# A graph layer's degree count: one-hots from VectorE alone, or with sign functions from ScalarE

**Profile.** How to read it: one execution, slowest core, us unless ns; L and a number is a source line. 1 busy time by engine, 2 the same in 40 slices (tenths; PEclk the granted TensorE clock), 3 DMA queues, 4 the chain that set the end, 5 groups by cost and what they waited for, 6 DMA issues and landing times.

```text
span 612.7 us, 15633 instructions
## 1 busy us (share of the span) xinstructions
PE 538.7 (88%) x4415; PEld 510.1 (83%) x4416; DVE 485.1 (79%) x1220; ACT 353.7 (58%) x788; POOL 323.8 (53%) x302
## 2 busy tenths in 40 slices
PE   3999974999998677989989989999999999999960
PEld 3999972777776577989989989999999998999960
DVE  5999997677778778778778878878888887887830
ACT  0060000565655564867767868777787787787730
POOL 6000010007777775788885664665464665565644
PEclk9999999999999568999989999999999999999995
DMA  3990008314774473666555544545555454454432
GB/s 64 289 353 2 0 1 243 116 64 170 235 241 156 149 240 86 149 144 133 122 92 84 93 74 79 92 71 95 77 89 83 69 98 74 73 98 71 76 44 35
DMA packets 58649, 69.26 MB, mean 113 GB/s; under 512 B 12931, under 2 KB 44877, under 8 KB 58494
## 3 DMA queue, kind: packets, MB, share of 16 engines
q0 software_dynamic: 21312, 27.65, 25.5%
q1 hardware_dynamic: 37310, 41.31, 24.0%
HBM read 32.05 MB, written 36.87 MB: 112 GB/s over the span
## 4 chain that ended last, share of the span: by engine, by line
PE 42%; DMA 16%; DVE 15%; issue 13%; POOL 7%; DVEq 2%; ACT 2%; POOLq 1%; ACTq 0%; SPq 0%
DMA out_dram<-arena,y_row 14%; PE bank L996 12%; POOL out_dram L486 5%; PE bank L1038 4%; PE bank L1106 4%; PE bank L1108 4%; PE bank L1107 4%; PE bank L1123 2%; PE bank L1124 2%; PE bank L1122 2%; PE bank L1056 2%; PE bank L1093 2%; DVE stats L847 1%; DVE arena L845 1%; DVE htl L907 1%
## 5 line engine op out<-in xcount | busy, mean ns | idle before, releaser
L486 POOL DMA_INDIRECT out_dram<-arena,y_row x112 | 194.3, 1735 | 35.2 <-issue 34.0
L575 ACT ACTIVATE hbuf<-bank,b1cur 128x256 f32<-128x256 f32 x224 | 99.7, 472 | 87.1 <-PE bank L1108 87.0
L1106 PE MATMUL bank<-xth,w1cur 128*128 128x256 f32 x448 | 131.8, 294 | 19.6 <-DVE xtl L896 19.2
L459 POOL DMA_INDIRECT routed<-arena,dest x98 | 101.7, 1038 | 76.8 <-DVE dest L778 47.2
L1122 PE MATMUL bank<-w2h,hth 128*128 x448 | 130.2, 291 | 0.0
L1108 PE MATMUL bank<-xth,w1cur 128*128 128x256 f32 x448 | 128.7, 287 | 0.0
L1107 PE MATMUL bank<-xtl,w1cur 128*128 128x256 f32 x448 | 128.7, 287 | 0.0
L1123 PE MATMUL bank<-w2l,hth 128*128 x448 | 125.9, 281 | 0.0
L1124 PE MATMUL bank<-w2h,htl 128*128 x448 | 125.8, 281 | 0.0
L1106 PEld LDWEIGHTS bank<-xth,w1cur 128*128 128x128 f32 x448 | 87.6, 196 | 24.9 <-issue 20.3
L1107 PEld LDWEIGHTS bank<-xtl,w1cur 128*128 128x128 f32 x448 | 87.9, 196 | 0.0
(11 more groups left out here) (179 smaller groups left out, 871.1 us busy)
## 6 DMA issues: line engine op xcount, KB each, us to landing
xg<-routed SPq DMA_DIRECT2D x56, 259.0 KB
arena<-in_x_dram SPq DMA_DIRECT2D x6, 896.0 KB, 7.2
w2l<-in_L_ffn_W_dram SPq DMA_DIRECT2D x1, 4096.0 KB, 18.7
w1r<-in_L_ffn_W_dram SPq DMA_DIRECT2D x2, 2048.0 KB, 20.8
out_dram<-arena SPq DMA_DIRECT2D x7, 512.0 KB, 3.4
routed<-pad_rows SPq DMA_DIRECT2D x9, 259.0 KB, 4.3
out_dram<-arena SPq DMA_DIRECT2D x6, 384.0 KB, 2.6
out_dram<-arena,y_row POOLq DMA_INDIRECT x112, 4.2
```

Of the source, the lines that this page charges most:

```text
L459: pool.indirect_dma_start(out=routed[:, :], out_offset=bass.IndirectOffsetOnAxis(dest[0:rows, g % RINGS, k, j:j + 1], 0), in_=ring[g % RIN ...
L486: pool.indirect_dma_start(out=out[:, :], out_offset=bass.IndirectOffsetOnAxis(y_row[:, q, h:h + 1], 0), in_=ybuf[:, q % 2, h, :], in_offse ...
L575: act.activation(hbuf[:, b, m, :], bank[2 + 2 * b + m // 2][:, (m % 2) * TILE:(m % 2 + 1) * TILE], ACT.Gelu, bias=b1cur[:, b, m:m + 1]).th ...
L1106: pe.matmul(o, w1cur[:, b, 0, cols], xth[:, b, k, :], start=(k == 0), stop=False)
```

**Old kernel.**

| What | Value |
|---|---|
| Time, median of 3 runs | 618.25 us (616.58 to 618.61) |
| The profiled execution's own time | 614.76 us |
| Its span in the profile | 612.7 us |
| TensorE matmul (PE) busy | 538.7 us, 88% |
| VectorE (DVE) busy | 485.1 us, 79% |
| ScalarE (ACT) busy | 353.7 us, 58% |
| GpSimd (POOL) busy | 323.8 us, 53% |
| Count: first matmul starts, VectorE reads the counts | 10.60 us, 88.03 us |
| w1: two loads | 2048 KB each |

**Task.**

```python
deg = zeros(num_nodes).at[dst].add(1.0)
degree_cent = deg / (num_nodes - 1)
betweenness = degree_cent * noise * 0.1 + degree_cent
closeness = 1.0 / (degree_cent + 1e-08)
eigenvector = sqrt(degree_cent)
feats = concat([c[:, None] * W_c + b_c for each of the four])      # 4 x 64 columns
x = x + relu(feats @ W1 + b1) @ W2 + b2
...
xn = layernorm(layernorm(x)) * gamma + beta
# top 2 of 8 experts by xn @ Wr + br, weights by softmax
x = x + sum_e w[:, e] * (gelu(xn @ W1[e] + b1[e]) @ W2[e] + b2[e])
```

**Patch.** For 24 chunks the count is as before. For the other 26 VectorE makes only the high one-hot. ScalarE makes in advance, for all columns of these chunks, the 64 functions sign(2*low - 2j + 1), one instruction for each j over 256 columns (16 chunks, written into the space of w2h) or 160 columns (10 chunks, into that of w1r). TensorE sums them in a second bank; differences of neighbouring columns of that sum, halved, give counts. One-hots now lie contiguous for each column, in place of interleaved by four; the broadcast operands hold each value twice. The weights of a product are 128 columns wide in place of 98 (the 30 beyond are other one-hots or zeros, and their rows are not read). The rounding of w2 waits for the first 36 chunks, and the loads of w1 stand behind the x loads and wait for the end of the count.

```diff
-QUAD = 4
+PAIR = 2
+STEPS_A, STEPS_B = 16, 10
+PLAIN_A, PLAIN_B = 20, 4
...
-        oh_hi = hist(4 * HI * OH_TILES // 2).bitcast(BF16).rearrange("p (b q j t) -> p b q j t", b=4, j=HI, t=QUAD)
+        OH_HI = OH_TILES * HI + P - HI
+        oh_hi = hist(4 * OH_HI // 2).bitcast(BF16).rearrange("p (b n) -> p b n", b=4)
         at_dst = used[0]
-        oh_lo = hist(4 * LO * OH_TILES // 2).bitcast(BF16).rearrange("p (b q j t) -> p b q j t", b=4, j=LO, t=QUAD)
-        num_hi = hist(HI * QUAD // 2).bitcast(BF16).rearrange("p (j t) -> p j t", t=QUAD)
-        num_lo = hist(LO * QUAD // 2).bitcast(BF16).rearrange("p (j t) -> p j t", t=QUAD)
-        dst_hi = hist(ECOLS // 2).bitcast(BF16)
-        dst_lo = hist(ECOLS // 2).bitcast(BF16)
+        oh_lo = hist(4 * LO * OH_TILES // 2).bitcast(BF16).rearrange("p (b t j) -> p b t j", b=4, j=LO)
+        num_hi = hist(HI // 2).bitcast(BF16).rearrange("p (j u) -> p j u", u=PAIR)
+        num_lo = hist(LO // 2).bitcast(BF16).rearrange("p (j u) -> p j u", u=PAIR)
+        dst_hi = hist(ECOLS).bitcast(BF16).rearrange("p (c u) -> p c u", u=PAIR)
+        dst_lo = hist(ECOLS).bitcast(BF16).rearrange("p (c u) -> p c u", u=PAIR)
 
         dst_i = view(at_dst, ECOLS).bitcast(I32)
         lo_i = view(at_dst + ECOLS, ECOLS).bitcast(I32)
-        hi_i = view(at_dst - ECOLS, ECOLS).bitcast(I32)
+        hi_i = hist(ECOLS).bitcast(I32)
+        edge = hist(LO)
+
+        cols_a, cols_b = STEPS_A * OH_TILES, STEPS_B * OH_TILES
+        steps_a = w2h[:, 0:cols_a * LO // 2].bitcast(BF16).rearrange("p (c j) -> p c j", j=LO)
+        steps_b = w1r[:, 0:cols_b * LO // 2].bitcast(BF16).rearrange("p (c j) -> p c j", j=LO)
...
-            for k in range(KD):
-                sp.dma_start(w1r[:, :].rearrange("p (e k h) -> p e k h", e=E, k=KD)[:, :, k, :],
-                             w1[:, k * P:(k + 1) * P, :].rearrange("e p h -> p e h")).then_inc(S["w1_in"], 16)
...
+            sp.wait_ge(S["degree"], 1)
+            for k in range(KD):
+                sp.dma_start(w1r[:, :].rearrange("p (e k h) -> p e k h", e=E, k=KD)[:, :, k, :],
+                             w1[:, k * P:(k + 1) * P, :].rearrange("e p h -> p e h")).then_inc(S["w1_in"], 16)
...
-                pool.iota(t, pattern=[[1, n], [0, QUAD]], base=0, channel_multiplier=0,
+                pool.iota(t.rearrange("p j u -> p (j u)"), pattern=[[1, n]], base=0, channel_multiplier=0,
                           allow_small_or_imprecise_dtypes=True).then_inc(S["numbers"], 1)
+            pool.memset(oh_hi[:, :, OH_TILES * HI:OH_HI], 0.0).then_inc(S["numbers"], 1)
+            pool.iota(edge, pattern=[[-2, LO]], base=1, channel_multiplier=0,
...
-            act.wait_ge(S["w2_in"], 16)
-            for e in range(E):
-                act.copy(w2h[:, e * EW:(e + 1) * EW], w2l[:, e * EW:(e + 1) * EW].bitcast(F32)).then_inc(S["w2_high"], 1)
+            def steps(out, first, count):
+
+                for j in range(LO):
+                    made = act.activation(out[0:EP, :, j], dst_lo[0:EP, first:first + count, 0], ACT.Sign,
+                                          bias=edge[0:EP, j:j + 1], scale=2.0)
+                made.then_inc(S["steps_made"], 1)
+
+            act.wait_ge(S["numbers"], 4)
+            act.wait_ge(S["edges_ready"], 1)
+            steps(steps_a, 0, cols_a)
+            steps(steps_b, cols_a, cols_b)
...
+            act.wait_ge(S["onehot_used"], PLAIN_A + STEPS_A)
+            act.wait_ge(S["w2_in"], 16)
+            for e in range(E):
+                act.copy(w2h[:, e * EW:(e + 1) * EW], w2l[:, e * EW:(e + 1) * EW].bitcast(F32)).then_inc(S["w2_high"], 1)
...
-            dve.tensor_copy(dst_hi[0:EP, :], hi_i[0:EP, :]).then_inc(S["dve_step"], 1)
-            dve.tensor_copy(dst_lo[0:EP, :], lo_i[0:EP, :]).then_inc(S["dve_step"], 1)
-            steps[0] += 2
-            dve.wait_ge(S["dve_step"], 4)
+            dve.tensor_copy(dst_lo[0:EP, :, :], lo_i[0:EP, :].unsqueeze(2).to_broadcast([EP, ECOLS, PAIR])).then_inc(S["edges_ready"], 1)
+            dve.tensor_copy(dst_hi[0:EP, :, :], hi_i[0:EP, :].unsqueeze(2).to_broadcast([EP, ECOLS, PAIR])).then_inc(S["dve_step"], 1)
+            steps[0] += 1
+            dve.wait_ge(S["dve_step"], 3)
+            dve.wait_ge(S["edges_ready"], 1)
             dve.wait_ge(S["numbers"], 2)
 
-            def onehots(c, b):
-
-                cols = bass.ds(c * OH_TILES, OH_TILES)
-                quads = OH_TILES // QUAD
-                dve.tensor_tensor(oh_hi[0:EP, b, :, :, :],
-                                  dst_hi[0:EP, cols].rearrange("p (q t) -> p q t", t=QUAD).unsqueeze(2).to_broadcast([EP, quads, HI, QUAD]),
-                                  num_hi[0:EP, :, :].unsqueeze(1).to_broadcast([EP, quads, HI, QUAD]), ALU.is_equal)
-                dve.tensor_tensor(oh_lo[0:EP, b, :, :, :],
-                                  dst_lo[0:EP, cols].rearrange("p (q t) -> p q t", t=QUAD).unsqueeze(2).to_broadcast([EP, quads, LO, QUAD]),
-                                  num_lo[0:EP, :, :].unsqueeze(1).to_broadcast([EP, quads, LO, QUAD]), ALU.is_equal).then_inc(S["onehot"], 1)
-
+            def onehots(first, b, low=True):
+
+                cols = bass.ds(first, OH_TILES)
+                hi, lo = [EP, OH_TILES, HI // PAIR, PAIR], [EP, OH_TILES, LO // PAIR, PAIR]
+                made = dve.tensor_tensor(oh_hi[0:EP, b, 0:OH_TILES * HI].rearrange("p (t j u) -> p t j u", t=OH_TILES, u=PAIR),
+                                         dst_hi[0:EP, cols, :].unsqueeze(2).to_broadcast(hi),
+                                         num_hi[0:EP, :, :].unsqueeze(1).to_broadcast(hi), ALU.is_equal)
+                if low:
+                    made = dve.tensor_tensor(oh_lo[0:EP, b, :, :].rearrange("p t (j u) -> p t j u", u=PAIR),
+                                             dst_lo[0:EP, cols, :].unsqueeze(2).to_broadcast(lo),
+                                             num_lo[0:EP, :, :].unsqueeze(1).to_broadcast(lo), ALU.is_equal)
+                made.then_inc(S["onehot"], 1)
+
+            plain = cols_a + cols_b
             for b in range(4):
-                onehots(b, b)
-            with dve.Fori(1, CHUNKS // 4) as i:
+                onehots(plain + OH_TILES * b, b)
+            with dve.Fori(1, PLAIN_A // 4) as i:
                 for b in range(4):
                     dve.wait_ge(S["onehot_used"], 4 * i + b - 3)
-                    onehots(4 * i + b, b)
-            for c in range(CHUNKS - 2, CHUNKS):
-                dve.wait_ge(S["onehot_used"], c - 3)
-                onehots(c, c % 4)
+                    onehots(4 * OH_TILES * i + plain + OH_TILES * b, b)
+            for c in range(STEPS_A):
+                dve.wait_ge(S["onehot_used"], PLAIN_A + c - 3)
+                onehots(OH_TILES * c, c % 4, low=False)
+            done = PLAIN_A + STEPS_A
+            for c in range(PLAIN_B):
+                dve.wait_ge(S["onehot_used"], done + c - 3)
+                onehots(plain + OH_TILES * (PLAIN_A + c), c % 4)
+            for c in range(STEPS_B):
+                dve.wait_ge(S["onehot_used"], done + PLAIN_B + c - 3)
+                onehots(cols_a + OH_TILES * c, c % 4, low=False)
...
-            then(dve.tensor_scalar(fw[:, 0, :], bank[0][0:HI, 0:LO], 1.0 / (N - 1), None, ALU.mult))
+            then(dve.tensor_copy(fw[:, 11, :], bank[1][0:HI, 0:LO]))
+            dve.tensor_tensor(fw[:, 10, 0:LO - 1], fw[:, 11, 0:LO - 1], fw[:, 11, 1:LO], ALU.subtract)
+            then(dve.tensor_tensor(fw[:, 10, LO - 1:LO], fw[:, 11, LO - 1:LO], fw[:, 11, 0:1], ALU.add))
+            then(dve.scalar_tensor_tensor(fw[:, 11, :], fw[:, 10, :], 0.5, bank[0][0:HI, 0:LO], ALU.mult, ALU.add))
+            then(dve.tensor_scalar(fw[:, 0, :], fw[:, 11, :], 1.0 / (N - 1), None, ALU.mult))
...
-            pe.matmul(bank[0][0:HI, 0:LO], zero_b[0:EP, 0:HI], zero_b[0:EP, 0:LO], start=True, stop=False)
+            for plain in range(2):
+                pe.matmul(bank[plain][:, 0:LO], zero_b[0:EP, 0:P], zero_b[0:EP, 0:LO], start=True, stop=False)
 
             def count(c, b):
                 pe.wait_ge(S["onehot"], c + 1)
                 for t in range(OH_TILES):
-                    mm = pe.matmul(bank[0][0:HI, 0:LO], oh_hi[0:EP, b, t // QUAD, :, t % QUAD],
-                                   oh_lo[0:EP, b, t // QUAD, :, t % QUAD], start=False, stop=False)
+                    mm = pe.matmul(bank[0][:, 0:LO], oh_hi[0:EP, b, t * HI:t * HI + P],
+                                   oh_lo[0:EP, b, t, :], start=False, stop=False)
                 mm.then_inc(S["onehot_used"], 1)
 
-            with pe.Fori(0, 4) as i:
+            def count_steps(c, b, made, first):
+                pe.wait_ge(S["onehot"], c + 1)
+                for t in range(OH_TILES):
+                    mm = pe.matmul(bank[1][:, 0:LO], oh_hi[0:EP, b, t * HI:t * HI + P],
+                                   made[0:EP, first + t, :], start=False, stop=False)
+                mm.then_inc(S["onehot_used"], 1)
+
```

(33 more changed lines are left out.)

**Outcome.** The edit cost 9.6% of the run time.

The changed kernel took 677.61 us (673.14 to 678.52) where the kernel before took 618.43 us beside it: ratio 1.096, 95% interval 1.0926 to 1.0994. It is 59.2 us slower. The forecast was 607 us.

A forecast was written before the change was run, and what follows sets the result against it. The degree count was taken to bound the kernel until 88 us, VectorE and TensorE pacing it together at 1.49 us a chunk. Sum: 618.25 - 13 (features ending earlier) + 2 (w1 stall) = 607 us, range 600 to 616 us.

The forecast's parts named there:

- The price of ScalarE's 128 sign functions: Degree count: 0.39 us for 256 columns, less for 160; sets take about 25 and 20 us, ready near 38 and 59 us.
- sign functions at double cost: Way to slower in the degree count: sign functions would alone end near 103 us, about 645 us; slower overall had 0.14.
- VectorE (0.89 and 0.60 us) and TensorE (93 ns a product) pace the count together: Degree count before the change: both engines need 1.49 us a chunk and bound the kernel until 88 us.
- fewer low one-hots pay only if TensorE gets faster: Degree count: dropping 26 low one-hots saves VectorE 15.6 us, useful only if TensorE falls to 0.9 us a chunk.
- TensorE's product falls to 56 ns: Degree count: products with contiguous 128x128 weights and 64 columns take 56 ns in place of 93 ns, 0.9 us a chunk.
- The forecast's row, eight products in 0.45 us: The eight products of L1065, already in the new form, used to price the count's products at 56 ns each.
- The rival that one-hots in pairs cost VectorE double: Degree count: VectorE loses its fast mode, one-hots take about 117 us for 74, about 660 us; slower overall had 0.14.
- The 1 to 3 us of stall for the late w1: Node stage: 4 MB of w1 queue with x loads and first stores, costing 1 to 3 us of stall.
- the 13 us of transfer: Node stage: transfer time of the 4 MB of w1, of which 1 to 3 us was expected to show as stall.
- The rest of the sum: Degree count and features: features start at about 74 us in place of 88 us; the expert stage is unchanged.
- the forecast's 13 us: Gain from the faster degree count: features end some 13 us earlier, before 2 us is added back.

**Why the prediction was wrong.**

The main cause of the slowdown is the 128-byte step between the values that one sign function writes. The kernel took 677.61 us in place of 618.43 us. With w1 loaded in four pairs of 512 KB behind the first stores, in place of two loads of 2048 KB ahead of them, it took 669.04 us, and with that and the sign functions laid in runs of four values it took 603.16 us: the layout of the sign functions alone is worth 65.9 us. With the layout alone changed, each function written contiguously, it took 629.75 us. In the changed kernel each function holds ScalarE 1.15 us over 256 columns and 0.73 us over 160; written in runs or contiguously they cost 0.40 and 0.32 us. TensorE waited 40.1 us for the first set of functions and 27.2 us for the second, and VectorE for TensorE. Swapping sign for tanh, or reading without a step, left 73.8 and 46.5 us for the two sets of 64 as they were.

Point by point:

- **The price of ScalarE's 128 sign functions, 0.39 us for 256 columns and less for 160: this step failed.** It priced a strided write by a row with a contiguous output of the same size. The function, the bias operand and the count were right, since the contiguous version costs 0.40 us. What it left out is that every value goes 128 bytes beyond the last. Busy time over elements gives 73.8 us / (64 x 256) = 4.5 ns a value, and 46.6 / (64 x 160) = 4.6 ns: in this layout the time goes with the number of values, nearly all of it. The sets were thus ready at 84 and 130 us where 38 and 59 us were forecast. TensorE wanted the first at 44 us, near the 42 us of the forecast, and the second, held back by the first, at 103 us where the forecast had 62 us. The Trainium skill, "ScalarE: Activation LUTs", section "What ACT_TABLE_LOAD costs", gives one element per cycle for every function and, for a bias by pointer, about 280 ns + 0.833 ns an element, less 93 ns of overlap back to back. That is 400 and 320 ns here; the contiguous versions agree at 402 and 320 ns, and the version with the step does not.

- **A rival named the term, but not its cause, and at too low a price.** The prediction had one sentence for sign functions at double cost (about 645 us). The cost was 2.9-fold (1.15 against 0.40 us). The row that priced the functions was a ScalarE write without a step, so nothing in it bore on this layout.

- **That VectorE (0.89 and 0.60 us) and TensorE (93 ns a product) pace the count together, and that fewer low one-hots pay only if TensorE gets faster: borne out as far as tested.** With the new one-hot layout alone TensorE's 800 products fell from 74.7 to 49.5 us and the kernel took 617.09 us beside 617.30 us. VectorE paced it, and 3.5 us of VectorE's other work (splitting the bias and the mix), which had run while TensorE lagged, now stood on the path. Fewer low one-hots with the old layout were not tried.

- **That TensorE's product falls to 56 ns: nearly right.** It came to 61 to 63 ns, busy time over count. The forecast's row, eight products in 0.45 us, lay in a stretch with a granted clock of 0.50. The change altered the width of the weights (98 to 128 columns), their step (8 to 2 bytes) and the step of the moving operand (8 to 2 bytes). The last did not do it: with the new weights and a moving operand in steps of 8 bytes a product took 61 ns. Which of the other two did stays open. The Trainium skill, "TensorE: Matmul & The Clock Gate", section "Weight-path perf modes — Fast Weight Load (FWL) and DoubleRow", says that the fast weight load takes all 128 columns and a type other than fp32, packed or strided; the fall fits it, and no run here separates it.

- **The rival that one-hots in pairs cost VectorE double: did not happen.** The distances between its instructions stayed 0.89 and 0.60 us.

- **The 1 to 3 us of stall for the late w1: undersized.** The node stage took 120.2 us where it took 110.3 us before. The first group's store took 13.27 us behind the 4 MB (the median store took 3.3 us), and ScalarE needs that store to finish before it overwrites the rows. In four pairs behind the stores the same bytes cost 8.6 us less (677.61 to 669.04 us), and the node stage took 111.3 us. The prediction had the 13 us of transfer about right and guessed that most of it would be hidden; about two thirds were not.

- **The rest of the sum held.** With both costs gone VectorE reads the counts at 74.64 us (forecast about 74, before 88.03), and the kernel takes 603.16 us beside 615.86 us, 12.7 us faster; the forecast's 13 us were for this part alone, with w1 to be taken off. With w1 loaded as in the change such a kernel would be about 4 us faster than the kernel before, where the forecast had 11: an estimate from the 12.7 and the 8.6 us, as it was not run. That makes about 614 us, within the range of 600 to 616 us, and what it lacks to the forecast is the undersized stall.

**What to carry to other kernels.**

Price an instruction by a row with the same step on its output as well as the same size: here one layout choice cost 1.15 us in place of 0.40 us. When one engine writes a tile in one order and another reads it in the other, give neither the whole step. Runs of four bf16 values (8 bytes) cost ScalarE nothing. They cost TensorE little enough to stay behind VectorE's pace here, 60 ns a product against 56 ns; where TensorE is the bound and its clock is high, they can double the product. And a large load put ahead of small stores in one queue held the first of them for 13.27 us, where the median store took 3.3 us; cut it and put the pieces behind what is waited for.

**What the runs showed of the hardware.**

- ScalarE's writes of bf16: step of 128 bytes, 4.5 ns a value; contiguous, in runs of 16 or in runs of 4 values, 0.40 us for 256 values and 0.32 us for 160, overhead included.
- TensorE's moving operand, 64 columns of bf16 against weights of 128 contiguous columns, in ns from the start of one product to the start of the next where TensorE waits for nothing. Contiguous: 53 ns at a granted clock of 0.50 (the 1.2 GHz level), 29 to 32 ns at 1.00 (2.4 GHz). Step of 8 bytes: 60 ns at both. Step of 512 bytes (320 in the second set): 110 to 112 ns at both. Step of 32 bytes: 118 ns, at the lower pace as far as its neighbours tell. So the contiguous product follows the clock, and the stepped ones do not. A step of 8 bytes costs 7 ns at the lower level and about 30 ns at the upper one.

The changed kernel's products with the contiguous operand (start, duration, what; L1038 has both one-hots, L1045 the sign functions as moving operand). The first line lies among the chunks with both one-hots, the second to the fourth on either side of a fall of the granted clock:

```profile
20.86 1.03 PE L1038 MATMUL bank<-arena 125*128 125x64 bf16 x16 [0.45 <-DVE arena L684]
...
95.97 0.64 PE L1045 MATMUL bank<-w2h,arena 125*128 125x64 bf16 x16 [0.25 <-DVE arena L680]
98.95 0.68 PE L1038 MATMUL bank<-arena 125*128 125x64 bf16 x16 [0.81 <-DVE arena L684]
100.44 1.03 PE L1038 MATMUL bank<-arena 125*128 125x64 bf16 x16 [0.81 <-DVE arena L684]
```

Windows of that run (first fence), of the one with runs of 4 values (second) and of the one with contiguous sign functions (third). Columns: window, its length, then PE busy and count first, and PEclk after the five engines. The counts take in products that reach over an edge of the window:

```profile
92.00:97.00 5.00, 3.38 (x87) 2.67 (x83) 5.00 (x7) 5.00 (x9) 0.00 (x0) 1.00 0.00 0
100.20:103.00 2.80, 2.07 (x32) 1.75 (x32) 2.80 (x5) 2.80 (x5) 0.00 (x0) 0.50 0.00 0
```

```profile
44.00:58.00 14.00, 14.00 (x236) 14.00 (x234) 13.32 (x16) 13.42 (x44) 0.00 (x0) 1.00 0.01 2
63.50:66.50 3.00, 3.00 (x53) 3.00 (x52) 3.00 (x4) 3.00 (x4) 0.00 (x0) 0.50 0.00 0
```

```profile
48.00:56.00 8.00, 8.00 (x74) 8.00 (x73) 3.99 (x6) 8.00 (x26) 0.00 (x0) 0.50 0.00 1
76.80:80.00 3.20, 3.20 (x31) 3.20 (x30) 2.27 (x3) 3.18 (x5) 0.00 (x0) 1.00 0.00 0
```

A printed 1.00 is not always the upper level. The windows print it for 20 to 40 us too, yet 16 products took 1.03 us there, as at 0.50 further on. In this trace the records of the clock begin at 89.7 us, and the products go from 53 to 29 ns just there, TensorE having worked without a pause since 84.12 us; ahead of the first record the 1.00 says nothing. All the products with a step of 32 bytes fell into such a stretch (the records of that run begin at 79.1 us). Its contiguous products right behind them went at 53 ns, the lower pace. Why the clock fell in some of the runs was not looked into.

- The Trainium skill, "SBUF — State Buffer", section "Door 1: The DMA port swizzle (why `[64,N]` ≈ `[32,N]`)", speaks of 16-byte lines, of at least two accesses to a line for full bandwidth, and of a penalty for each crossing to a new line. The steps of 32 and 512 bytes, one value to a line, agree with it: 118 and 111 ns against 53 ns. With a step of 8 bytes there are two values to a line, and TensorE still took 60 ns where a contiguous operand took 29 to 32 ns at the upper level, so two accesses did not give it the full pace. For ScalarE's writes, runs of 8 bytes were free and a step of 128 bytes was not.
